# Sixteen of a tile's removals of found values move from VectorE to ScalarE and GpSimd, and the sort takes its pairs in turns

## The chip, the cores and the metric

The kernel runs on one core of one Trainium2 chip. The metric is the time of one execution on the device in microseconds. Three runs of the kernel before gave a median of 17405.56 us (17403.56 to 17408.1). The profile comes from a further execution of its own, which took 17402.34 us.

## The reference, cut to what matters

64 images of 3x224x224 are cut into patches and embedded in 192 features, with one class token each: 197 tokens an image, 12608 in all. One linear attention layer (no softmax) is added, and then a layer of experts, which is nearly all of the time:

```python
h = tok(x); h = h + attn(layernorm(h)); h = h + ffn(layernorm(h))
# ffn, for hidden_states of 192 features, 16 experts, K = 96:
y = moe_mlp(hidden_states, sg_w, su_w, sd_w)
for i in range(16):
    gate_feature = hidden_states * pe[i] @ gate_w + gate_b        # 192 values a token
    gate_weight, gate_idx = top_k(gate_feature, 96)               # sorted, with places
    gate_weight = softmax(gate_weight)
    gathered = take_along_axis(hidden_states, gate_idx)
    y = y + moe_mlp(gathered * gate_weight, eg_w[i], eu_w[i], ed_w[i])
```

and a layer norm and a small MLP on y. For each token and expert, the upper 96 of 192 values have to be found in order, with their places.

## The kernel before, in words

`phase_a` makes the first two images. `phase_b` runs over 99 tiles of 128 tokens; its body number k has three generations of tiles in it. VectorE (DVE) sorts tile k. TensorE (PE), ScalarE (ACT) and GpSimd (POOL) gather for tile k-1 and finish tile k-2. While k is below 62 the same three engines also make one more image in each body (the attention of image k+2). There are so 61 bodies that sort, gather and make an image (1 to 61), 37 that sort and gather only (62 to 98), and bodies 0, 99 and 100 with less in them. The bodies are loops with one program for two tiles.

**The sort.** The 16 experts lie in the tile `g` (128x16x192) as eight pairs. One step is `sort_round(parity, pair, r)` for both experts of a pair: `max` (L1502) takes the eight greatest values into `w`, `max_index` (L1505) their places into `idx`, and, but for the last of the 12 rounds, `match_replace` (L1516) puts the lowest number in their place in `g`. 96 steps make a tile: pair 0 with its 12 rounds, then pair 1, and so on. 88 of them have a removal for the two experts.

**The gather.** The other engines work in 48 rounds a body (16 for each of three parts of 512 places) in an order written out by hand; each engine runs its own instructions strictly in that order. A round r of the gather:

- PE: `broadcast(r)` (L927, L928) into `pair`, which has one buffer and waits for the mark of round r-1; `candidates(r-1)` (L940); `accumulate(r-3)` (L953), which waits for `kept` of r-3; `down` (L1001) of the block begun three rounds before; `hidden` (L989), the first products of a block of experts, in rounds 3, 5, 7 ... 17, then 23, 25, 27, 29, 31, 33, 41, 43, 45 and 47; then stages of the image, and gate products of the next tile (L915) in some rounds.
- ACT: `mark(r)` (L1187), which waits for the broadcast; `copy_candidates(r-1)` (L1193); for a block its two activations (L1291, L1292), which wait for `hidden`; stages of the image; copies of the gates into `g` (L1161). At round 2 the 16 exponentials of the softmax (L1284).
- POOL: `split_index` in some rounds (L1362, L1365, L1367: the digits of 512 places), `keep(r-1)` (L1392: candidates times marks, waits for the copy of r-1; PE's accumulate waits for it), normalising (L1373) in rounds 11, 13, 15, 17, weighing (L1382) in 19, 35 and 48, `activate` (L1387) for a block. With an image, `norm_rows` (L1405) at rounds 7 and 31.

The hand-written constants place the uses of the one bank `p_misc` (`X_ROUND`, `GATE_ROUNDS`) and the work on the places (`FLOAT_ROUNDS`, `SPLIT_ROUNDS`, `CAST_ROUNDS`). DVE starts a body with `nmax` (L1480), for which ACT's first instruction of the body waits, and makes three small reciprocals at fixed steps (`sort_step`), of which L1491 is the one that the norm of tile k-2 waits for. SP issues the DMAs that place the digits (`place_terms`), load and store.

## Time and profile before

| | |
|---|---|
| median of the runs | 17405.56 us |
| profiled execution | 17402.34 us |
| its span | 17400.5 us |
| DVE busy | 16954.1 us (97%) |
| PE busy | 15135.9 us (87%) |
| ACT busy | 11916.2 us (68%) |
| POOL busy | 9411.8 us (54%) |
| mean granted clock of PE | 0.949 of full speed |

Busy time is that of each engine's own instructions, and idle time is what is left of the span. An instruction's row gives where it is in the code, what it writes and reads, how often it ran and how long one took. Instructions of one engine can overlap by some tenths of a microsecond, so that the time from start to start says more than the mean duration.

### The profile page before, as it was taken

The numbers are of one execution on the slowest core, as the hardware profiler recorded it, in microseconds if no ns is written. First come the engines' busy times: TensorE is split into PE (matmuls) and PEld (weight loads), VectorE is DVE, ScalarE is ACT, GpSimd is POOL, SyncE is SP. The second block draws the span as 40 slices with busy tenths as digits, with TensorE's granted clock in tenths as the row PEclk, the third lists the DMA queues.
The fourth block names the chain that finished last, engine by engine and source line by source line (L and its number), as shares of the span: only waits on it lengthen the run. The fifth ranks groups of instructions, "written<-read, shape, count | busy, mean of one in ns | idle before, by whom it ended". The sixth has DMA issues, their size and how long they took to land.

```text
span 17400.5 us, 331481 instructions
## 1 busy us (share of the span) xinstructions
PE 15135.9 (87%) x67368; PEld 8978.9 (52%) x67368; DVE 16954.1 (97%) x92582; ACT 11916.2 (68%) x21908; POOL 9411.8 (54%) x9182
## 2 busy tenths in 40 slices
PE   5898988888888898988888889888888888888888
PEld 3555555555555555555555555544454445454545
DVE  7999999999999999999999999999999999999996
ACT  3777777777777777777777777666666666666666
POOL 2555555555555555555555555555555555555555
PEclk7999999999999999999999999999999999999999
DMA  1000000000000000000000000000000000000000
GB/s 42 18 22 19 22 19 22 19 21 19 22 19 21 19 22 19 21 19 21 19 20 20 21 19 20 13 14 14 13 14 15 12 15 12 15 12 15 13 15 11
DMA packets 750830, 317.39 MB, mean 18 GB/s; under 512 B 583923, under 2 KB 663635, under 8 KB 748179
## 3 DMA queue, kind: packets, MB, share of 16 engines
q1 hardware_dynamic: 748371, 291.80, 7.9%
q14 instruction: 1794, 14.70, 0.3%
q8 instruction: 665, 10.90, 0.3%
HBM read 91.59 MB, written 44.14 MB: 8 GB/s over the span
## 4 chain that ended last, share of the span: by engine, by line
PE 41%; DVE 39%; ACT 9%; issue 6%; POOL 4%; ACTq 0%; POOLq 0%; DVEq 0%; DMA 0%; another core or an unknown queue 0%
DVE idx L1505 14%; DVE g L1516 13%; PE acc L953 11%; DVE w L1502 11%; PE p_cand L940 7%; PE p_h L989 4%; PE p_y L1001 4%; PE p_misc L915 3%; PE pair L927 3%; PE pair L928 3%; ACT marks L1187 2%; ACT w L1284 2%; PE p_misc L1037 2%; POOL squares L1362 1%; POOL squares L1365 1%
## 5 line engine op out<-in xcount | busy, mean ns | idle before, releaser
L1392 POOL TENSOR_TENSOR cand<-marks,cand 128x512 f32<-128x512 bf16 x4728 | 5483.4, 1162 | 6168.5 <-ACT cand L1193 6162.6
L1505 DVE FIND_INDEX8 idx<-w,g 128x8 uint16<-128x192 f32 x19008 | 6457.3, 352 | 0.0
L1187 ACT ACTIVATE marks<-pair,slot_bias 128x1024 bf16<-128x1024 f32 x4728 | 5248.7, 1110 | 1145.1 <-PE pair L928 1134.3
L1516 DVE MATCH_REPLACE8 g<-w,g 128x192 f32<-128x192 f32 x17424 | 5838.9, 343 | 0.0
L1502 DVE MAX8 w<-g 128x8 f32<-128x192 f32 x19008 | 5790.8, 346 | 0.0
L953 PE MATMUL acc<-cand,gather 128*128 128x512 f32 x9456 | 4898.4, 601 | 588.4 <-ACT gat L1199 303.0
L940 PE MATMUL p_cand<-marks,xbd 128*128 128x512 bf16 x14184 | 3950.1, 388 | 0.0
L1193 ACT ACTIVATE cand<-p_cand 128x512 f32<-128x512 f32 x4728 | 2799.2, 592 | 14.5 <-PE p_cand L940 14.4
L953 PEld LDWEIGHTS acc<-cand,gather 128*128 128x128 f32 x9456 | 1786.8, 193 | 1450.4 <-POOL cand L1392 436.6
L927 PE MATMUL pair<-terms,pick 128*128 128x512 bf16 x4728 | 1859.9, 393 | 630.5 <-ACT marks L1187 522.0
L940 PEld LDWEIGHTS p_cand<-marks,xbd 128*128 128x128 bf16 x14184 | 1407.0, 99 | 1764.6 <-issue 173.1
L915 PE MATMUL p_misc<-gatew,xt 96*128 96x384 f32 (+1 forms) x3196 | 1327.6, 542 | 751.5 <-ACT gwt L1207 694.9
L989 PEld LDWEIGHTS p_h<-gwt,w_gu 96*96 96x96 f32 x12672 | 1557.8, 163 | 802.0 <-issue 793.4
L928 PE MATMUL pair<-terms,pick 128*128 128x512 bf16 x4728 | 1844.5, 390 | 0.0
L989 PE MATMUL p_h<-gwt,w_gu 96*96 96x128 f32 x12672 | 1647.9, 273 | 6.5 <-ACT act L1292 5.1
L1001 PEld LDWEIGHTS p_y<-w_dn,act 96*128 96x128 f32 x6336 | 1124.2, 190 | 763.6 <-issue 732.2
L1387 POOL TENSOR_TENSOR act<-act 96x256 f32<-96x256 f32 x1782 | 1289.7, 724 | 385.7 <-ACT act L1292 385.4
L1291 ACT ACTIVATE act<-p_h 96x256 f32<-96x256 f32 x1782 | 675.6, 379 | 1171.1 <-PE p_h L989 1008.5
L1505 DVE MATCH_VALUE_LOAD idx<-w,g 128x8 f32 x19008 | 1382.6, 73 | 0.0
L1516 DVE MATCH_VALUE_LOAD g<-w,g 128x8 f32 x17424 | 1337.8, 77 | 0.0
L1001 PE MATMUL p_y<-w_dn,act 96*128 96x192 f32 x6336 | 1296.1, 326 | 1.8 <-POOL act L1387 1.8
L915 PEld LDWEIGHTS p_misc<-gatew,xt 96*128 96x128 f32 (+1 forms) x3196 | 638.3, 209 | 1086.0 <-ACT gwt L1207 715.8
(154 smaller groups left out, 12463.9 us busy)
## 6 DMA issues: line engine op xcount, KB each, us to landing
terms<-digits SPq DMA_DIRECT2D x594, 128.0 KB, 2.3
terms<-squares SPq DMA_DIRECT2D x594, 128.0 KB, 2.3
xbd<-parts_scratch SPq DMA_DIRECT2D x4752, 3.0 KB
patches_b<-in_patches SPq DMA_DIRECT2D x62, 591.0 KB, 4.2
xin<-x_scratch SPq DMA_DIRECT2D x100, 96.0 KB, 1.9
xsh<-x_scratch SPq DMA_DIRECT2D x99, 96.0 KB, 1.9
h1t<-h_scratch SPq DMA_DIRECT2D x99, 96.0 KB, 2.0
out_rows<-res SPq DMA_DIRECT2D x99, 96.0 KB, 1.7
```

The source lines that it names most:

```text
L915: mm = nc.tensor.matmul(p_misc[:, 0:2 * D], xt[0:HALF + f, f, :], gatew[0:HALF + f, f, 2 * q * D:2 * (q + 1) * D], start=f == 0, stop=f == 1)
L927: nc.tensor.matmul(pair[:, 0, :], pick[:, grp, :], terms[c][:, half, 0, :], start=True, stop=True)
L940: mm = nc.tensor.matmul(p_cand[:, u % 2, :], xbd[:, m, u % n].rearrange("p a b -> p (a b)"), marks[u % RING][:, 0, :], start=m == 0, stop= ...
L953: nc.tensor.matmul(acc[:, :], gather[:, first:first + 128], cand[u % DEEP][:], start=grp == 0, stop=grp == last).then_inc(s_acc, 1)
L989: mm = nc.tensor.matmul(p_h[0:HALF, m * 128:(m + 1) * 128], w_gu[:, e, m * HALF:(m + 1) * HALF], gwt[(e // BATCH) % 2][:, e % BATCH, :], s ...
L1001: mm = nc.tensor.matmul(p_y[:, 0:D], act_s[b % 2][:, 0, f * 128:(f + 1) * 128], wd, start=b == 0 and f == 0, stop=b == BLOCKS - 1 and f == 1)
L1187: nc.scalar.activation(marks[u % RING][:], pair[:], ACT.Relu, bias=slot_bias[:], scale=-1.0).then_inc(s_hot, 1)
L1193: nc.scalar.activation(cand[u % DEEP][:], p_cand[:, u % 2, :], ACT.Copy).then_inc(s_cs, 1)
L1392: nc.gpsimd.tensor_tensor(cand[u % DEEP][:], marks[u % RING][:, 1, :], cand[u % DEEP][:], ALU.mult).then_inc(s_kept, 1)
L1502: nc.vector.max(tops[i], feats[i]).then_inc(s_sort, 1)
L1505: op = nc.vector.max_index(idx[:, 2 * pair + i, 8 * r:8 * r + 8], tops[i], feats[i])
L1516: nc.vector.match_replace(feats[i], tops[i], feats[i], LOWEST).then_inc(s_sort, 1)
```

## The change

Rounds 3 and 7 of each pair (16 steps of 96) no longer end with `match_replace`. The pairs are sorted in turns of four rounds: pairs 0, 1, 2, 3 with rounds 0 to 3, the same with rounds 4 to 7 and 8 to 11, then pairs 4 to 7 likewise. For each of the 16 removals (`KILLS`) ACT compares the values with the eighth found (`compare`, two `Sign` and one `Identity`), and POOL makes of it what is added to `g` (`remove`, four instructions in three dependent steps; values equal to the eighth are told apart by their place). They stand in rounds 3, 5, ... 17 and 27, 29, ... 41, and DVE waits for them when the pair's turn comes again, 12 steps after the removal was offered. The work on the places moves: part 0 in rounds 25, 26, 28 of its own body, parts 1 and 2 in rounds 0 to 8 of the next. The gate products go to other rounds, and the ring of candidates has four buffers for six.

```diff
-DEEP = 6
+DEEP = 4
-X_ROUND, EXP_ROUND, SHARED_ROUND = 5, 2, 18
-GATE_ROUNDS = [8, 14, 20, 26, 32, 38, 44, 3]
+X_ROUND, EXP_ROUND, SHARED_ROUND = 10, 2, 18
+GATE_ROUNDS = [20, 23, 26, 28, 3, 4, 6, 7]
-PART_PAIRS, FOUND_ROUND = [3, 6], 2
-SPLIT_ROUNDS = [22, 40]
-FLOAT_ROUNDS = [21, 39]
-CAST_ROUNDS, LAST_CAST_ROUND = [24, 42], 2
+STREAMS = [[0, 4], [1, 5], [2, 6], [3, 7]]
+RUN = 4
+ORDER = [(pairs[s // ROUNDS], s % ROUNDS + j) for s in range(0, 2 * ROUNDS, RUN) for pairs in STREAMS for j in range(RUN)]
+KILLS = [(pair, r) for pair, r in ORDER if r % RUN == RUN - 1 and r < ROUNDS - 1]
+KILL_ROUNDS = [2 * (ORDER.index(kill) // RUN + 1) + 1 for kill in KILLS]
+LATE_FLOAT_ROUND, LATE_SPLIT_ROUNDS, LATE_CAST_ROUNDS = 5, [1, 6], [3, 8]
+FLOAT_ROUND, SPLIT_ROUND, CAST_ROUND = 25, 26, 28
...
                     if gathers(k):
-                        place_terms(k - 1, PARTS - 1)
+                        place_terms(k - 1, 1)
+                        place_terms(k - 1, 2)
...
+                def compare(k, parity, n):
+
+                    pair, r = KILLS[n]
+                    act.wait_ge(s_offer, len(KILLS) * k + n + 1)
+                    wait(act, s_lost, len(KILLS) * k + n)
+                    for i in range(2):
+                        nc.scalar.activation(below[:, i, :], g[:, 2 * pair + i, :], ACT.Sign, scale=-1.0,
+                                             bias=w[parity][:, 2 * pair + i, 8 * r + 7:8 * r + 8])
+                    nc.scalar.activation(limit[:], idx[:, 2 * pair:2 * pair + 2, 8 * r + 7], ACT.Identity,
+                                         scale=1.0 / WIDE, bias=half_place[:]).then_inc(s_below, 1)
...
+                            if r in KILL_ROUNDS:
+                                compare(k, parity, KILL_ROUNDS.index(r))
                             if r == X_ROUND:
                                 copy_xt(k)
...
+                    def remove(n):
+
+                        pair, _ = KILLS[n]
+                        both = slice(2 * pair, 2 * pair + 2)
+                        wait(pool, s_kill, n)
+                        pool.wait_ge(s_below, len(KILLS) * k + n + 1)
+                        nc.gpsimd.tensor_tensor(fate[:], below[:], place[:].unsqueeze(1).to_broadcast([128, 2, D]),
+                                                ALU.add).then_inc(s_fate, 1)
+                        pool.wait_ge(s_fate, len(KILLS) * k + n + 1)
+                        pool.sem_inc(s_held, 1)
+                        for i in range(2):
+                            op = nc.gpsimd.tensor_scalar(fate[:, i, :], fate[:, i, :], limit[:, i:i + 1], LOWEST,
+                                                         ALU.is_lt, ALU.mult)
+                        op.then_inc(s_lost, 1)
+                        pool.wait_ge(s_lost, len(KILLS) * k + n + 1)
+                        nc.gpsimd.tensor_tensor(g[:, both, :], g[:, both, :], fate[:], ALU.add).then_inc(s_kill, 1)
...
+                        if gathers(k) and u in LATE_SPLIT_ROUNDS:
+                            split_index(k - 1, 1 + LATE_SPLIT_ROUNDS.index(u))
+                        if sorts(k) and u == SPLIT_ROUND:
+                            split_index(k, 0)
+                        if sorts(k) and u in KILL_ROUNDS:
+                            remove(KILL_ROUNDS.index(u))
                         if gathers(k):
                             if 1 <= u < PARTS * groups_of(k) + 1:
                                 keep(u - 1)
...
-                        if r:
-
-                            dve.wait_ge(s_sort, incs - 1 + i)
+                        if (pair, r - 1) in KILLS:
+
+                            dve.wait_ge(s_kill, KILLS.index((pair, r - 1)) + 1)
+                        elif r:
+
+                            dve.wait_ge(s_sort, done["replaced", pair, i])
...
                     for i in range(2):
-                        if r < ROUNDS - 1:
+                        if r < ROUNDS - 1 and (pair, r) not in KILLS:
                             nc.vector.match_replace(feats[i], tops[i], feats[i], LOWEST).then_inc(s_sort, 1)
```

## Rows read from the trace of the kernel before

**Rows 1.** The page: busy time of the engines, share of the span, instructions.

```profile
PE 15135.9 (87%) x67368; PEld 8978.9 (52%) x67368; DVE 16954.1 (97%) x92582; ACT 11916.2 (68%) x21908; POOL 9411.8 (54%) x9182
```

**Rows 2.** Stretches: one body with an image and one without; the columns are in the first line.

```profile
core 0: us, PE busy (x) PEld busy (x) DVE busy (x) ACT busy (x) POOL busy (x), PEclk, DMA share, GB/s
6364.60:6538.90 174.30, 157.56 (x715) 94.65 (x714) 171.18 (x935) 124.75 (x233) 99.26 (x100) 0.97 0.09 20
12608.50:12782.00 173.50, 147.99 (x638) 85.46 (x638) 170.86 (x934) 114.01 (x204) 90.76 (x84) 0.92 0.07 14
```

**Rows 3.** The line L1480 (nmax), in a stretch with images and one without.

```profile
L1480 DVE TENSOR_SCALAR nmax<-w x32: 174/240/329, 3754.4 to 9150.6; 128x16 f32<-128x16 f32 x32
...
L1480 DVE TENSOR_SCALAR nmax<-w x32: 174/175/176, 11574.2 to 16917.7; 128x16 f32<-128x16 f32 x32
```

**Rows 4.** Who waited for whom: total us, times, longest; the whole span.

```profile
DVE nmax L1480 <- remote: 114.6, 45, 2.8
...
DVE rdev_i L1545 <- ACT dev_i L1231: 62.0, 57, 1.6
```

**Rows 5.** The same view, from 11700 to 17300 us alone (no images).

```profile
ACT digits L1172 <- DVE nmax L1480: 260.4, 33, 9.6
...
PE p_misc L1009 <- POOL yn L1452: 151.2, 32, 5.1
```

**Rows 6.** DVE in order of time, one step of the sort: start, us, instruction.

```profile
9007.62 0.60 DVE L1502 MAX8 w<-g 128x8 f32<-128x192 f32 x2
...
9008.80 0.07 DVE L1516 MATCH_VALUE_LOAD g<-w,g 128x8 f32 x1
...
9009.45 0.60 DVE L1502 MAX8 w<-g 128x8 f32<-128x192 f32 x2
```

**Rows 7.** Groups of instructions by line: count, busy us, mean ns, idle before.

```profile
L1387 POOL TENSOR_TENSOR act<-act 96x256 f32<-96x256 f32 x1782 | 1289.7, 724 | 385.7 <-ACT act L1292 385.4
...
L1365 POOL TENSOR_SCALAR squares<-squares 128x512 f32<-128x512 f32 x297 | 574.6, 1935 | 56.5 <-POOL squares L1362 56.5
...
L1382 POOL TENSOR_TENSOR w<-gat,w 128x512 f32<-128x512 f32 x297 | 377.1, 1270 | 203.0 <-ACT gat L1199 203.0
...
L1373 POOL TENSOR_TENSOR w<-w,rtotal 128x384 f32<-128x384 f32 x396 | 326.6, 825 | 0.0
...
L1284 ACT ACT_TABLE_LOAD x99 | 127.0, 1283 | 1.8
...
L1452 POOL TENSOR_SCALAR yn<-y,ynmu,rstd_b 128x192 f32<-128x192 f32 x99 | 49.4, 499 | 293.8 <-DVE rstd_b L1491 293.8
...
L1319 ACT ACTIVATE yn<-y,ynmu 128x192 f32<-128x192 f32 x99 | 44.3, 448 | 0.4 <-POOL ynmu L1446 0.4
...
L1231 ACT ACTIVATE dev_i<-ssq_i,eps_i 99x2 f32<-99x2 f32 x124 | 36.7, 296 | 1.5
```

**Rows 8.** All engines in order of time, one round with a block.

```profile
12656.35 1.02 PE L953 MATMUL acc<-cand,gather 128*128 128x512 f32 x2
...
12656.92 0.59 ACT L1193 ACTIVATE cand<-p_cand 128x512 f32<-128x512 f32 x1
...
12657.65 1.16 POOL L1392 TENSOR_TENSOR cand<-marks,cand 128x512 f32<-128x512 bf16 x1 [1.34 <-ACT cand L1193]
...
12658.29 0.38 ACT L1291 ACTIVATE act<-p_h 96x256 f32<-96x256 f32 x1 [0.78 <-PE p_h L989]
...
12658.83 1.11 ACT L1187 ACTIVATE marks<-pair,slot_bias 128x1024 bf16<-128x1024 f32 x1
```

**Rows 9.** Line L1187 (marks), rounds 4 to 18, without and with an image.

```profile
L1187 ACT ACTIVATE marks<-pair,slot_bias x15: 1107/1109/1115, 12629.3 to 12670.9; 128x1024 bf16<-128x1024 f32 x15
...
L1187 ACT ACTIVATE marks<-pair,slot_bias x15: 1104/1113/1115, 6393.1 to 6437.2; 128x1024 bf16<-128x1024 f32 x15
```

**Rows 10.** Line L1187 (marks), rounds 28 to 42, without and with an image.

```profile
L1187 ACT ACTIVATE marks<-pair,slot_bias x15: 1104/1113/1116, 12703.2 to 12751.4; 128x1024 bf16<-128x1024 f32 x15
...
L1187 ACT ACTIVATE marks<-pair,slot_bias x15: 1096/1113/1117, 6475.9 to 6517.1; 128x1024 bf16<-128x1024 f32 x15
```

More of the change, by code:

```diff
@@ L118, in exists @@
         return True
-    if name == "gate" and q == GATES - 1:
+    if name == "gate" and q >= EARLY_GATES:
         return 1 <= k < TILES
@@ L125, in exists, with after_run @@
     return k >= 2
-PART_PAIRS, FOUND_ROUND = [3, 6], 2
-SPLIT_ROUNDS = [22, 40]
-FLOAT_ROUNDS = [21, 39]
-CAST_ROUNDS, LAST_CAST_ROUND = [24, 42], 2
-SORT_INCS = 2 * 2 * ROUNDS * (E // 2)
+STREAMS = [[0, 4], [1, 5], [2, 6], [3, 7]]
[3 more added lines that the diff above has]
+KILL_ROUNDS = [2 * (ORDER.index(kill) // RUN + 1) + 1 for kill in KILLS]
+def after_run(pairs, place):
+    return (max(ORDER.index((pair, ROUNDS - 1)) for pair in pairs) // RUN + 1) * RUN + place
+EARLY_GATES = GATES // 2
+FREED_STEPS = [after_run([pair], 1) for pair in range(EARLY_GATES)]
+FOUND_STEP = after_run([0, 1, 2], 2)
+LATE_FLOAT_ROUND, LATE_SPLIT_ROUNDS, LATE_CAST_ROUNDS = 5, [1, 6], [3, 8]
+FLOAT_ROUND, SPLIT_ROUND, CAST_ROUND = 25, 26, 28
+SORT_INCS = 2 * 2 * ROUNDS * (E // 2) - 2 * len(KILLS)
 SPLIT = 3
@@ L568, in phase_b @@
         gat = sb("gat", [128, WIDE])
+        below = sb("below", [128, 2, D], BF16)
+        fate = sb("fate", [128, 2, D])
+        place = sb("place", [128, D])
+        limit = sb("limit", [128, 2])
+        half_place = sb("half_place", [128, 1])
         act_s = [sb(f"act{b}", [HALF, 2, 2 * 128]) for b in range(2)]
@@ L698, in phase_b @@
             raw_w = cand[3][0:HALF, 0:2 * D]
[L699 to L700 removed]
+            pe_l = cand[2][0:E, D:2 * D]
+            pe_t = cand[1][0:HALF, 2 * E:4 * E]
             with nc.Block() as block:
@@ L704, in _ @@
                     sp.dma_start(pos_w, t["pos_w"]).then_inc(s_pe, 16)
+                    sp.dma_start(place[:], t["place"]).then_inc(s_pe, 16)
                     sp.dma_start(posT[0:HALF, :], t["posT"]).then_inc(s_pe, 16)
@@ L1491, in norm_reciprocal, with sort_round @@
                     nc.vector.reciprocal(rstd[:], sd[:]).then_inc(s_rs, 1)
-                def sort_round(parity, pair, r):
-                    incs = 4 * (ROUNDS * pair + r)
+                def sort_round(parity, step, done):
+                    pair, r = ORDER[step]
                     feats = [g[:, 2 * pair + i, :] for i in range(2)]
                     tops = [w[parity][:, 2 * pair + i, 8 * r:8 * r + 8] for i in range(2)]
+                    best = []
                     for i in range(2):
-                        if r:
-                            dve.wait_ge(s_sort, incs - 1 + i)
+                        if (pair, r - 1) in KILLS:
+                            dve.wait_ge(s_kill, KILLS.index((pair, r - 1)) + 1)
+                        elif r:
+                            dve.wait_ge(s_sort, done["replaced", pair, i])
                         nc.vector.max(tops[i], feats[i]).then_inc(s_sort, 1)
+                        done["all"] += 1
+                        best.append(done["all"])
                     for i in range(2):
-                        dve.wait_ge(s_sort, incs + 1 + i)
+                        dve.wait_ge(s_sort, best[i])
                         op = nc.vector.max_index(idx[:, 2 * pair + i, 8 * r:8 * r + 8], tops[i], feats[i])
@@ L1507, in sort_round @@
                             op.then_inc(s_sort, 1)
-                        if r == FOUND_ROUND and i == 1 and pair in PART_PAIRS:
+                            done["all"] += 1
+                        elif i == 1 and (pair, r) in KILLS:
+                            op.then_inc(s_offer, 1)
+                        elif i == 1 and step in FREED_STEPS:
+                            op.then_inc(s_gf, 1)
+                        elif i == 1 and step == FOUND_STEP:
                             op.then_inc(s_found, 1)
-                        if r == 1 and i == 1 and pair:
-                            op.then_inc(s_gf, 1)
                     for i in range(2):
-                        if r < ROUNDS - 1:
+                        if r < ROUNDS - 1 and (pair, r) not in KILLS:
                             nc.vector.match_replace(feats[i], tops[i], feats[i], LOWEST).then_inc(s_sort, 1)
+                            done["all"] += 1
+                            done["replaced", pair, i] = done["all"]
                 def body(k, parity):
@@ L1523, in body @@
                         wait(dve, s_tp, E // BATCH * (k - 2) + 2)
-                        wait(dve, s_flt, PARTS * k - 1)
-                        dve.wait_ge(s_g, GATES * k + GATES // 2)
+                        wait(dve, s_flt, PARTS * (k - 1) + 1)
+                        dve.wait_ge(s_g, GATES * k + EARLY_GATES)
                         nc.vector.tensor_copy(carrier[:], eps[:])
+                    done = {"all": 0}
                     for step in range(ROUNDS * E // 2):
                         if sorts(k):
+                            if ORDER[step] == (2, 0):
+                                wait(dve, s_flt, PARTS * (k - 1) + 2)
+                                nc.vector.tensor_copy(carrier[:], eps[:])
                             if step == ROUNDS * E // 4:
@@ L1535, in body @@
                                 nc.vector.tensor_copy(carrier[:], eps[:])
-                            sort_round(parity, step // ROUNDS, step % ROUNDS)
+                            sort_round(parity, step, done)
                         if gathers(k):
@@ L1616 @@
         "gather": gather.astype(np.float32),
+        "place": np.repeat(np.arange(D, dtype=np.float32)[None] / WIDE, 128, axis=0),
         "slot_bias": (1.0 - slot * slot)[:, None],
```

42 lines of the change are left out of this document (22 added, 20 removed).

## The prediction

> **What bounds the kernel now.** I read the busy times first [rows 1]: DVE at 97% looks like the bound, PE has 87%. The next views correct that. A body with an image lasts (9150.6 - 3754.4) / 31 = 174.07 us, one without (16917.7 - 11574.2) / 31 = 172.37 us [rows 3]. DVE is busy 171.2 and 170.9 us in them [rows 2], and idles at two places only: 114.6 us in all at the turn of the loop, and 62.0 us for `dev_i` of the image [rows 4]. So with an image DVE waits about 1 us a body for ACT, and PE is busy 157.6 of 174.3 us: the chain of PE, ACT and POOL sets 174 us, and DVE hangs 1 or 2 us behind it. Without an image PE has 148.0 us, and it is the others that wait for DVE: ACT 260.4 / 33 = 7.9 us a body for `nmax`, PE 151.2 / 32 = 4.7 us for `yn`, which waited for DVE's reciprocal [rows 5]. There the gather alone would take 172.4 - 12.6 = 159.8 us.
>
> A faster DVE is therefore worth nothing in 61 bodies with an image and at most 12 us in 37 without one. What matters is what the change does to the gather.
>
> **What DVE gains.** One step lasts 9009.45 - 9007.62 = 1.83 us, its removal 9009.45 - 8.80 = 0.65 us [rows 6]. 16 times 0.65 = 10.4 us a body. A run of four steps with one removal less takes 4 x 1.83 - 0.65 = 6.67 us, 24 runs 160 us.
>
> **What one removal costs the others.** ACT: two Sign of 128x192, nearest row 448 ns, and an Identity of 128x2, nearest 296 ns [rows 7]: 1.19 us, less the overlap of neighbours (two activations of 0.38 take 0.54 us from 12658.29 to 12658.83 [rows 8]): 1.0 us. POOL: the first addition as L1373, same size, one operand broadcast: 0.83; two `tensor_scalar` of 192 elements: 0.50 each by L1452, whose scalars are both pointers, 1935 x 192 / 512 = 0.73 by L1365, whose scalars are constants; the form here is mixed, and I take 0.50, the row with the same size; the last addition, two f32 tensors, 1270 x 384 / 512 = 0.95 by L1382; two waits of POOL for itself, 56.5 / 297 = 0.19 each [rows 7]. Sum 3.2 us, up to 3.7. 16 of them are 51 us of POOL a body, which has 99 busy [rows 2]: it fits by the total. It does not by its place.
>
> By the GPSIMD Engine Reference of the Trainium skill (3, Performance versus the Vector engine) GpSimd needs about 2.6 cycles of 1.2 GHz for an element of two-input work, 1.8 at best for one input, and is the wrong engine for elementwise work. 384 elements give 0.83 us as L1373 has. As an estimate by that page the removal is 2 x 0.83 + 2 x 0.29 + 0.38 = 2.6 us, and the forecast would be 0.6 x 14 x 98, some 800 us, lower.
>
> **The loop that it closes.** In round r of the change `remove` stands ahead of `keep(r-1)` on POOL, and waits for `compare`, which ACT has behind the two activations of round r's block. PE's `accumulate(r-1)`, in round r+2, waits for that `keep`; behind it on PE stands `hidden` of round r+2, for which ACT's activations of round r+2 wait, behind which stands the next `compare`. In order of time, from one compare to the next:
>
> ACT to POOL 0.14 (copy ends 12657.51, keep starts 12657.65 [rows 8]); remove 3.2; keep 1.16; to PE 0.14, by the same hop; from the start of accumulate to the end of the activations 12658.83 - 12656.35 = 2.48 [rows 8]; compare 1.0. Sum 8.1 us for two rounds. It holds wherever the later round has a block: 5, 7, ... 17 (seven times), 29, 31, 33 and 41 (four times).
>
> **First stretch, marks 4 to 18.** Before 41.6 us without and 44.1 us with an image [rows 9], 6 us for two rounds. After: 7 x 8.1 = 56.7. In the interval from 5 to 7 POOL also has the split of part 2 (2 x 1.94 + 1.16 + 2 x 0.19 = 5.4): 0.14 + 3.2 + 1.16 + 0.72 (L1387) + 5.4 + 1.16 = 11.8, so 3.5 over 8.2; with an image `norm_rows` puts 1.0 more ahead of the next removal. The image's own stages stand on ACT ahead of `compare` in rounds 9, 15, 17; I add the 44.1 - 41.6 = 2.5 that they take now. Result 60.2 without (+18.6), 63.7 with an image (+19.6).
>
> **Second stretch, marks 28 to 42.** Before 48.2 us without an image, of which 4.7 is the wait for DVE, so 43.5; with it 41.2 [rows 10]. After: 4 x 8.1 = 32.4; the three intervals to 35, 37 and 39 are bounded by POOL at 0.14 + 3.2 + 2 x 1.16 = 5.7, plus one weighing (1.27) and one `activate` (0.72): 19.1. Sum 51.5: +8.0 and +10.3. In rounds 3 and 27, where no loop is yet closed, ACT's compare costs its 1.0 each: +2 (1.9 with the overlap).
>
> **Edits that I cost at nothing.** The gates leave rounds 8, 14, 32, 38, 44 for 4, 6, 7, 23, 28: PE and ACT have the same instructions; one at 23 comes, that of 44 goes, the others fall where PE waits for the loop. X goes from 5 to 10, under the same wait. Splits and casts are as many as before; the cast at 3 takes the place of that at 2 beside the exponentials. Four candidates' buffers: copy r-1 in round r needs accumulate r-5, issued in round r-2, so no wait; if POOL fell two rounds behind, it would be one more reason to stall, of the same stall. On SP the terms of part 2 now wait until ACT's cast of round 8, and the loads of `xsh`, `h1t` and the store stand behind; `xsh` is wanted in round 18 and `h1t` in round 34: covered by ten rounds. Broadcast 32 wants part 2. The late loads: one DMA of a place table, once.
>
> **DVE afterwards.** Kill 0 is made in round 3, kill 7 in round 17. DVE wants kill 7 before step 44, 11 x 6.67 = 73 us after `nmax`; the gather has it at 20.8 + 1 + 60 + 3.4 = 85 us without an image (mark 4 at 12629.3, 20.8 us after that body's `nmax` at 12608.5 [rows 2, 9]), so DVE idles 12 us and its gain is gone; behind that waiting `max` stands the whole rest of the sort. The other wait that is added, ACT's for DVE's offer, costs nothing: removal m is offered 6.67 (m+1) us after `nmax`, 53 us for the eighth, and asked for at 80 or later; behind it would stand gate copies and the next mark. DVE is late by less than the gather, and ACT waits for DVE no more: the 7.9 and 4.7 us go.
>
> **Sum.** Without an image: 18.6 + 1.9 + 8.0 - 7.9 - 4.7 = +15.9 us (188 us a body; DVE would need 160 + 2 for the turn + some 20 of waits). With an image: 19.6 + 1.9 + 10.3 = +31.8 us (206 us). 61 x 31.8 + 37 x 15.9 = 1940 + 588 = 2528; body 0, which gathers nothing, gives back 10. From the profiled execution's 17402, 3 us under the median of the runs: 17402 + 2518 = 19,920 us.
>
> Bounds for what no row shows: `tensor_scalar` at 0.73 and Sign at its full 0.448 give L = 8.7, 0.6 x 14 x 98 = +820; image stages and the split hidden after all give -3 to -7 a body, down to 19,300. PE at a lower granted clock, 0.92 now in the less busy body against 0.97 [rows 2], stretches the 2.48. Own range of the forecast: 19,300 to 20,900.
>
> **Rivals.**
> - *POOL's throughput alone.* If the compare does not wait behind the block, an interval is POOL's sum: 0.14 + 3.2 + 2 x 1.16 + 0.72 = 6.4, with a normalising of 0.83 (four of them) 7.2. First stretch 48.0 + 3.5 or 4.5: +9.9 or +8.4; second 19.1 + 4 x 6.4 = 44.7: +1.2 or +3.5. Without an image 9.9 + 1.9 + 1.2 - 12.6 = 0, with one +13.8, plus some 5 of the 99.3 - 90.8 = 8.5 us that POOL works more there [rows 2]: 17402 + 61 x 19 = 18,560. For it: POOL idles most before `keep` now. Against: the written order. 20 in 100.
> - *Faster: the cover holds and DVE is relieved.* Where DVE ends last (37 bodies), it loses 10.4 us, to 162, and the gather's 159.8 has room for it if `keep` may come a round late at no cost. With an image nothing. 17402 - 37 x 10.4 = 17,020 us. It decides from where keep(r-1) is done before PE wants it, some 4 us after the compare; 0.14 + 3.2 + 1.16 = 4.5 is over that, and the slack of later rounds cannot repay the next interval. 7 in 100.
> - *Sign costs table loads.* If Sign lies in another table than Silu, each compare brings two loads of 1.283 us [rows 7] into the loop: 2.57 x 14 to 16 = 36 to 41 a body, 98 bodies: some 23,500 us. Relu, Copy, Square and Identity need no load in this kernel; Sign isn't in it. 8 in 100. The Trainium skill (ScalarE: Activation LUTs, Table sets: the hidden batching unit) says that cheap functions (it names relu, copy, identity, abs) lie in every set.
> - *Both effects small, no change:* 3 in 100.
>
> **How the numbers follow.** The forecast has 62 in 100. The range 18,500 to 21,200 us takes in the forecast with its bounds and the first rival, and leaves out the table loads, the faster case and no change, 18 together. Faster by over 0.2% (about what a measurement of this kernel can tell): 0.07; within it 0.03; slower 0.90.
>
> **What would show it.** Bodies of about 206 and 188 us between two `nmax`; compares 8 us apart in rounds 3 to 17; PE idle before `accumulate`, ended by POOL's `keep`, in odd rounds; POOL idle before its first addition, ended by ACT's Identity; DVE waiting before `max` for POOL. Removals near 3.2 us. If compares stand 6.4 us apart, it is the first rival; if ACT's load count rises by some 3000, the third; if bodies without an image take 162 us, I was wrong about the loop.

## The result: 27.5% slower, on the forecast side and far outside its range

| | before | after |
|---|---|---|
| median | 17405.03 us | 22200.73 us |
| ratio | | 1.2751 (1.2729 to 1.2773) |
| DVE busy | 16954.1 us (97%) | 16094.0 us (72%) |
| PE busy | 15135.9 us (87%) | 17116.2 us (77%) |
| POOL busy | 9411.8 us (54%) | 15177.8 us (68%) |
| mean granted clock | 0.949 | 0.889 |

19,920 us were forecast with a range of 18,500 to 21,200. The page of the kernel after begins its list of groups so (columns as in [rows 7]):

```profile
L1566 DVE MAX8 w<-g 128x8 f32<-128x192 f32 x19008 | 5794.2, 346 | 4970.3 <-POOL g L1424 4969.8
L978 PE MATMUL acc<-cand,gather 128*128 128x512 f32 x9456 | 5663.4, 685 | 4024.6 <-POOL cand L1449 3890.5
L1449 POOL TENSOR_TENSOR cand<-marks,cand 128x512 f32<-128x512 bf16 x4728 | 5466.1, 1160 | 1469.5 <-ACT cand L1229 1469.2
...
L1415 POOL TENSOR_TENSOR fate<-below,place 128x384 f32<-128x384 bf16 x1584 | 1452.6, 917 | 3537.0 <-ACT limit L1207 3536.9
L1329 ACT ACTIVATE act<-p_h 96x256 f32<-96x256 f32 x1782 | 678.5, 381 | 4788.1 <-PE p_h L1014 4618.5
L1420 POOL TENSOR_SCALAR fate<-fate,limit 128x192 f32<-128x192 f32 x3168 | 2909.2, 929 | 328.6 <-POOL fate L1415 328.6
...
L1424 POOL TENSOR_TENSOR g<-g,fate 128x384 f32<-128x384 f32 x1584 | 1572.2, 993 | 132.2
```

The greatest idle times are new. The `max` of DVE, which waited for nobody, waits 4970 us for POOL's removal (L1424). PE's `accumulate` (L978) waits 3890 us for `keep` (L1449), and ACT's activations (L1329) 4618 us for the products behind it. POOL's own 3537 us before `fate` ended with ACT's compare. That is the ring of waits that the prediction named, and no engine is full. The line of `nmax`, with images and without (as [rows 3]):

```profile
L1540 DVE TENSOR_SCALAR nmax<-w x24: 174/175/176, 3909.7 to 9177.6; 128x16 f32<-128x16 f32 x24
...
L1540 DVE TENSOR_SCALAR nmax<-w x32: 174/175/925, 14639.2 to 21204.9; 128x16 f32<-128x16 f32 x32
```

(9177.6 - 3909.7) / 23 = 229.0 us and (21204.9 - 14639.2) / 31 = 211.8 us, where 206 and 188 were forecast. One ring of it without an image, in order of time (start, us, instruction, idle before it in brackets; DVE and the block's second activation are left out):

```profile
16411.27 0.29 ACT L1207 ACTIVATE limit<-idx,half_place 128x2 f32<-128x2 uint16 x1
...
16411.63 0.92 POOL L1415 TENSOR_TENSOR fate<-below,place 128x384 f32<-128x384 bf16 x1 [3.57 <-ACT limit L1207]
...
16412.75 1.83 POOL L1420 TENSOR_SCALAR fate<-fate,limit 128x192 f32<-128x192 f32 x2 [0.21 <-POOL fate L1415]
...
16414.67 0.99 POOL L1424 TENSOR_TENSOR g<-g,fate 128x384 f32<-128x384 f32 x1
16415.62 1.16 POOL L1449 TENSOR_TENSOR cand<-marks,cand 128x512 f32<-128x512 bf16 x1
...
16416.83 2.07 PE L978 MATMUL acc<-cand,gather 128*128 128x512 f32 x2 [2.97 <-POOL cand L1449]
...
16420.46 0.38 ACT L1329 ACTIVATE act<-p_h 96x256 f32<-96x256 f32 x1 [5.60 <-PE p_h L1014]
...
16421.00 0.79 ACT L1205 ACTIVATE below<-g,w 128x192 bf16<-128x192 f32 x2
...
16421.69 0.29 ACT L1207 ACTIVATE limit<-idx,half_place 128x2 f32<-128x2 uint16 x1
...
16422.06 0.92 POOL L1415 TENSOR_TENSOR fate<-below,place 128x384 f32<-128x384 bf16 x1 [2.70 <-ACT limit L1207]
```

and one in which TensorE was not slowed, with an image (a round in which products for the next tile's gates fill part of TensorE's wait):

```profile
8423.47 0.92 POOL L1415 TENSOR_TENSOR fate<-below,place 128x384 f32<-128x384 bf16 x1 [0.53 <-ACT limit L1207]
...
8424.60 1.85 POOL L1420 TENSOR_SCALAR fate<-fate,limit 128x192 f32<-128x192 f32 x2 [0.21 <-POOL fate L1415]
...
8426.53 0.99 POOL L1424 TENSOR_TENSOR g<-g,fate 128x384 f32<-128x384 f32 x1
...
8428.70 1.12 PE L978 MATMUL acc<-cand,gather 128*128 128x512 f32 x2 [1.55 <-POOL cand L1449]
...
8430.74 0.38 ACT L1329 ACTIVATE act<-p_h 96x256 f32<-96x256 f32 x1 [1.08 <-PE p_h L1014]
...
8432.34 0.92 POOL L1415 TENSOR_TENSOR fate<-below,place 128x384 f32<-128x384 bf16 x1 [1.40 <-ACT limit L1207]
```

From the start of one removal to that of the next 16422.06 - 16411.63 = 10.43 us and 8432.34 - 8423.47 = 8.87 us; the prediction had 8.1. The two differ in one place: from the start of `accumulate` to the block's activation 16420.46 - 16416.83 = 3.63 us against 8430.74 - 8428.70 = 2.04. In both, POOL has 0.9 us for each `tensor_scalar` (L1420, two in 1.85), where 0.50 were taken. The granted clock, in the second ring first, then in the first ring before its `accumulate` and from there to the activation (columns as in [rows 2]; the clock stands behind POOL's two numbers):

```profile
8424.60:8430.70 6.10, 4.55 (x23) 2.56 (x22) 4.25 (x24) 5.01 (x7) 6.02 (x7) 1.00 0.37 86
...
16413.00:16416.80 3.80, 0.86 (x4) 0.20 (x2) 1.10 (x6) 1.64 (x3) 3.72 (x5) 0.98 0.00 0
16416.80:16420.40 3.60, 3.57 (x11) 2.42 (x12) 3.60 (x21) 0.00 (x0) 2.56 (x3) 0.54 0.00 0
```

In the first ring TensorE does nothing from 16413.86 to 16416.83 (the 2.97 us in brackets) and has then 0.54 of its full clock, near 1.2 GHz, while it works on what the ring waits for.

### The profile page after: what moved, and what is told of

It is laid out like the page before. It is cut to its first block, busy times and chain, and to the rows that moved or that the text cites. A ratio compares the mean times of both kernels' runs of the same rounds, so it can differ in the third digit from the quotient of the medians.

```text
span 22205.6 us, 341095 instructions
## 1 busy us (share of the span) xinstructions
PE 17116.2 (77%) x66133; PEld 9700.1 (44%) x67356; DVE 16094.0 (72%) x86346; ACT 13341.6 (60%) x26657; POOL 15177.8 (68%) x15518
## 4 chain that ended last, share of the span: by engine, by line
PE 33%; POOL 33%; issue 16%; ACT 15%; POOLq 1%; DVE 1%; ACTq 0%; DMA 0%; DVEq 0%
PE acc L978 12%; POOL fate L1420 12%; POOL cand L1449 10%; PE p_h L1014 7%; POOL fate L1415 6%; PE p_cand L965 3%; ACT below L1205 3%; ACT w L1322 2%; ACT marks L1223 2%; PE p_y L1026 2%; PE p_misc L940 2%; PE pair L953 2%; ACT cand L1229 2%; PE p_misc L1062 2%; PE pair L952 1%
## 5 line engine op out<-in xcount | busy, mean ns | idle before, releaser
L978 PE MATMUL acc<-cand,gather 128*128 128x512 f32 x9456 | 5663.4, 685 | 4024.6 <-POOL cand L1449 3890.5
L1449 POOL TENSOR_TENSOR cand<-marks,cand 128x512 f32<-128x512 bf16 x4728 | 5466.1, 1160 | 1469.5 <-ACT cand L1229 1469.2
L1585 DVE MATCH_REPLACE8 g<-w,g 128x192 f32<-128x192 f32 x14256 | 4766.6, 341 | 0.0
L978 PEld LDWEIGHTS acc<-cand,gather 128*128 128x128 f32 x9456 | 1793.8, 208 | 5492.7 <-POOL cand L1449 4303.1
L965 PE MATMUL p_cand<-marks,xbd 128*128 128x512 bf16 x13882 | 4093.1, 403 | 15.3 <-issue 0.2
L1415 POOL TENSOR_TENSOR fate<-below,place 128x384 f32<-128x384 bf16 x1584 | 1452.6, 917 | 3537.0 <-ACT limit L1207 3536.9
L1329 ACT ACTIVATE act<-p_h 96x256 f32<-96x256 f32 x1782 | 678.5, 381 | 4788.1 <-PE p_h L1014 4618.5
L1420 POOL TENSOR_SCALAR fate<-fate,limit 128x192 f32<-128x192 f32 x3168 | 2909.2, 929 | 328.6 <-POOL fate L1415 328.6
L1014 PEld LDWEIGHTS p_h<-gwt,w_gu 96*96 96x96 f32 x12672 | 2074.6, 208 | 1109.3 <-issue 1100.7
L965 PEld LDWEIGHTS p_cand<-marks,xbd 128*128 128x128 bf16 x14184 | 1465.8, 103 | 1951.9 <-issue 485.2
L1014 PE MATMUL p_h<-gwt,w_gu 96*96 96x128 f32 x12672 | 2174.1, 329 | 6.5 <-ACT act L1330 5.1
L953 PE MATMUL pair<-terms,pick 128*128 128x512 bf16 x4726 | 1947.1, 412 | 106.4 <-issue 46.7
L952 PE MATMUL pair<-terms,pick 128*128 128x512 bf16 x3809 | 1571.8, 413 | 387.5 <-ACT marks L1223 280.0
L1424 POOL TENSOR_TENSOR g<-g,fate 128x384 f32<-128x384 f32 x1584 | 1572.2, 993 | 132.2
```

Of the source, the lines that this page charges most:

```text
L953: nc.tensor.matmul(pair[:, 1, :], pick[:, grp, :], terms[c][:, half, 1, :], start=True, stop=True)\
L965: mm = nc.tensor.matmul(p_cand[:, u % 2, :], xbd[:, m, u % n].rearrange("p a b -> p (a b)"), marks[u % RING][:, 0, :], start=m == 0, stop= ...
L978: nc.tensor.matmul(acc[:, :], gather[:, first:first + 128], cand[u % DEEP][:], start=grp == 0, stop=grp == last).then_inc(s_acc, 1)
L1014: mm = nc.tensor.matmul(p_h[0:HALF, m * 128:(m + 1) * 128], w_gu[:, e, m * HALF:(m + 1) * HALF], gwt[(e // BATCH) % 2][:, e % BATCH, :], s ...
L1415: nc.gpsimd.tensor_tensor(fate[:], below[:], place[:].unsqueeze(1).to_broadcast([128, 2, D]), ALU.add).then_inc(s_fate, 1)
L1420: op = nc.gpsimd.tensor_scalar(fate[:, i, :], fate[:, i, :], limit[:, i:i + 1], LOWEST, ALU.is_lt, ALU.mult)
```

## The experiments

The theory from here on: the gather sets the time by the ring compare, removal, `keep`, `accumulate`, `hidden`, activations, next compare. Rivals: VectorE's waiting sets it; ScalarE's added work does; the rearranged rounds cost a part. And two terms for the miss: the form of `tensor_scalar`, and TensorE's clock. Experiments 1, 9 and 10 were timed in several runs against the kernel before, the others in one run each; the four runs of the kernel after lie within 0.3% of each other, so differences of that size between single runs say nothing.

**1. All removals back on VectorE; the new order of pairs and rounds stays.**

```diff
-KILLS = [(pair, r) for pair, r in ORDER if r % RUN == RUN - 1 and r < ROUNDS - 1]
-KILL_ROUNDS = [2 * (ORDER.index(kill) // RUN + 1) + 1 for kill in KILLS]
+KILLS, KILL_ROUNDS = [], []
```

> The changed kernel with all 88 removals back on VectorE and nothing of the compare and the removal on ScalarE and GpSimd. The turns of the pairs, the rounds of the gates, splits and casts and the four candidate buffers stay. Theory of the loop (a removal ahead of keep on GpSimd delays TensorE, ScalarE and so the next compare): nearly all of the added 4800 us goes, 17,300 to 17,600 us. Theory of the rearranged rounds (the moved gates, splits and casts cost a good part, 7 and 4 us a body outside the two stretches): 17,800 to 18,100 us.

Measured 17326.65 us, ratio 0.9957 (0.9937 to 0.9977). So the whole loss is that of the removals, and the rest of the change is worth 0.4% by itself. The line of `nmax` with images, and who waited for it (total us, times, longest) in the whole span, from 3000 to 10000 us (images) and from 11500 to 17000 us (no images):

```profile
L1538 DVE TENSOR_SCALAR nmax<-w x32: 174/175/799, 3730.9 to 9078.6; 128x16 f32<-128x16 f32 x32
...
ACT digits L1196 <- DVE nmax L1538: 1008.5, 96, 79.1
...
ACT digits L1196 <- DVE nmax L1538: 221.8, 39, 8.5
...
ACT digits L1196 <- DVE nmax L1538: 492.4, 31, 17.4
```

(9078.6 - 3730.9) / 31 = 172.5 us in place of 174.1 [rows 3], and ACT waits for `nmax` in nearly every body: 221.8 / 39 = 5.7 us with an image and 492.4 / 31 = 15.9 us without. In the kernel before the gather set the time of a body with an image; with the gates, splits and casts where they are now (and four buffers for six) it is done 5.7 us before the sort there too, after some 172.5 - 5.7 = 167 us. Which of these moves did it was not tried.

**2. The removal behind `keep`.** In GpSimd's round it moves from ahead of `keep` to the end.

```diff
-                        if sorts(k) and u in KILL_ROUNDS:
-                            remove(KILL_ROUNDS.index(u))
                         if gathers(k):
...
                         for b in blocks_at(k, u):
                             activate(b)
+                        if sorts(k) and u in KILL_ROUNDS:
+                            remove(KILL_ROUNDS.index(u))
```

> The changed kernel with GpSimd's removal at the end of its round, behind keep, normalising, weighing and activate, in place of ahead of them. Theory of the loop: the loop is open, two rounds are bound by GpSimd's sum of 0.2 + 4.05 + 2 x 1.16 + 0.72 = 7.3 us (8.1 with a normalising) in place of 8.9 to 10.5; some 210 us a body with an image and 188 without, 20,000 to 20,600 us. Rival (VectorE's wait for the removal sets the time): the removal comes later than before, so 22,200 us or more.

Measured 19425.97 us, 2775 us less by a change of order alone, and some 570 below the least that was expected. The rival falls: POOL comes to the same removal later in its order, and the time drops.

Of the 4796 us that were lost, 2099 over experiment 1 are still there with the ring open. Rounds 9 to 17 of a body without an image, from the start of one removal to that of the fourth behind it, here, and then from compare to compare in the kernel after (columns as in [rows 2]):

```profile
15861.10:15892.00 30.90, 26.22 (x115) 15.19 (x116) 27.71 (x149) 20.78 (x41) 29.69 (x33) 0.94 0.00 1
...
18094.90:18135.00 40.10, 29.22 (x108) 16.76 (x108) 28.27 (x152) 18.79 (x38) 29.00 (x31) 0.86 0.00 1
```

With the ring open POOL is busy 29.69 of 30.90 us, and two rounds take 30.9 / 4 = 7.7 us: here it is POOL's own sum that sets the time. In the kernel after, the same work (29.00 us) takes 40.1, 10.0 us for two rounds; this surplus is the ring's, with what the lower clock adds to it.

**3. The compare ahead of the block.** On ScalarE it stands right behind the mark; GpSimd's removal is where the change has it.

```diff
                             if r < n:
                                 mark(k, r)
+                        if sorts(k) and r in KILL_ROUNDS:
+                            compare(k, parity, KILL_ROUNDS.index(r))
...
-                            if r in KILL_ROUNDS:
-                                compare(k, parity, KILL_ROUNDS.index(r))
```

> The changed kernel with ScalarE's compare right behind the mark of its round in place of behind the block's activations; GpSimd's removal stays ahead of keep. Theory of the loop: it needs both places, so this opens it as well as the removal's move did; two rounds are bound by GpSimd's sum of 7.3 to 8.1 us, 19,300 to 20,300 us. Rival (only that keep comes 4 us late counts, wherever the compare stands): 22,000 us or more.

Measured 19495.74 us. Opening the ring at another link does the same as opening it at the first; the rival, that only the late `keep` counts, falls.

**4. VectorE waits for nobody.** Compare and removal run in full, on a constant and a spare tile, and VectorE makes all 88 removals itself.

```diff
-                        nc.scalar.activation(below[:, i, :], g[:, 2 * pair + i, :], ACT.Sign, scale=-1.0,
+                        nc.scalar.activation(below[:, i, :], place[:], ACT.Sign, scale=-1.0,
...
-                        nc.gpsimd.tensor_tensor(g[:, both, :], g[:, both, :], fate[:], ALU.add).then_inc(s_kill, 1)
+                        nc.gpsimd.tensor_tensor(spare[:], fate[:], fate[:], ALU.add).then_inc(s_kill, 1)
...
-                        if (pair, r - 1) in KILLS:
-                            dve.wait_ge(s_kill, KILLS.index((pair, r - 1)) + 1)
-                        elif r:
+                        if r:
...
-                        if r < ROUNDS - 1 and (pair, r) not in KILLS:
+                        if r < ROUNDS - 1:
```

> All of compare and removal run on ScalarE and GpSimd in their places and with their waits, but read a constant tile and write a spare one; VectorE makes all 88 removals itself and waits for nobody. Theory of the loop: the gather sets the time whether VectorE waits or not, 22,000 to 22,300 us. Rival (VectorE's 4970 us of waiting for the removals set the time): 17,400 us.

Measured 21851.7 us. VectorE's 4970 us of waiting are not the cause: without them 21851.7 - 17405.0 = 4447 of the 4796 us, 93% of the loss, are still there. It is somewhat under the band that was expected; the addition on the spare tile reads one tile twice and takes 0.83 us in place of 0.99:

```profile
L1425 POOL TENSOR_TENSOR spare<-fate 128x384 f32<-128x384 f32 x1584 | 1309.1, 826 | 131.9
```

0.17 x 16 x 98 = 266 us of the 349, as an estimate. What the remaining 83 are I did not settle.

**5. The compare alone.** As 4, but GpSimd removes nothing (`remove` is not called).

> ScalarE's 16 compares stay in their places (they read a constant tile), GpSimd removes nothing, VectorE makes all 88 removals and waits for nobody. Theory of the loop: the compare alone holds no keep; its 1.0 us behind a block's activations adds at most 16 us to the gather, which without an image has them to spare (172.4 us) and with one has not: 17,300 to 18,200 us. Rival (ScalarE's added work is the main cost): over 20,000 us.

Measured 17525.53 us, 199 us over experiment 1: ScalarE's added work is a small part. It falls on the bodies with an image:

```profile
L1537 DVE TENSOR_SCALAR nmax<-w x31: 175/1116/1268, 3784.9 to 9065.3; 128x16 f32<-128x16 f32 x31
```

(9065.3 - 3784.9) / 30 = 176.0 us, 3.5 more than in experiment 1, and 61 x 3.5 = 214.

**6. The form of `tensor_scalar`.** First the lowest number through a pointer, as the limit is:

```diff
-                            op = nc.gpsimd.tensor_scalar(fate[:, i, :], fate[:, i, :], limit[:, i:i + 1], LOWEST,
+                            op = nc.gpsimd.tensor_scalar(fate[:, i, :], fate[:, i, :], limit[:, i:i + 1], lowest[:],
```

> The changed kernel with the lowest number given to GpSimd's tensor_scalar through a pointer, as the limit is, and not as a constant. If the form with two pointers takes 0.50 us (as the norm's does) and not 0.93, each removal is 0.86 us shorter and the loop of 14 intervals with it: 22,200 - 98 x 14 x 0.86 = 21,000 us. If the cost is that of is_lt, the time of one stays 0.93 and the run at 22,200 us.

Measured 22299.9 us. Then another operation:

```diff
-                            op = nc.gpsimd.tensor_scalar(fate[:, i, :], fate[:, i, :], limit[:, i:i + 1], LOWEST,
-                                                         ALU.is_lt, ALU.mult)
+                            op = nc.gpsimd.tensor_scalar(fate[:, i, :], fate[:, i, :], limit[:, i:i + 1], -1.0,
+                                                         ALU.subtract, ALU.mult)
```

> The changed kernel with subtract in place of is_lt and -1 in place of the lowest number in GpSimd's tensor_scalar, so that nothing is removed and the places found are not the reference's; all waits and counts stay. If is_lt is what makes 0.93 us of a tensor_scalar of 192 elements, one takes 0.50 us, the removal 3.2 us as forecast and the run 22,200 - 98 x 14 x 0.86 = 21,000 us. If any form with these scalars takes 0.93, nothing changes.

Measured 22302.38 us; nothing is removed here, but all waits stand. Both of my guesses missed, so the next run had two forms side by side (it removes nothing right either):

```diff
-                        for i in range(2):
-                            op = nc.gpsimd.tensor_scalar(fate[:, i, :], fate[:, i, :], limit[:, i:i + 1], LOWEST,
-                                                         ALU.is_lt, ALU.mult)
+                        nc.gpsimd.tensor_scalar(fate[:, 0, :], fate[:, 0, :], limit[:, 0:1], half_place[:],
+                                                ALU.add, ALU.mult)
+                        op = nc.gpsimd.tensor_scalar(spare[:, 1, :], fate[:, 1, :], limit[:, 1:2], LOWEST,
+                                                     ALU.is_lt, ALU.mult)
```

> The changed kernel with the two tensor_scalar of a removal in two other forms, so that nothing right is removed for the first expert of a pair and nothing at all for the second: one with add and multiply and two pointers, in place (the operations of the norm, 0.50 us there); one with is_lt and multiply as in the change, but written to another tile than it reads. If the pair add and multiply is what the norm's row owes its 0.50 us to, the first takes 0.50 and the second 0.93. If writing in place costs, the second takes 0.50 and the first 0.93. If it is the first, each removal is 0.43 us shorter: 22,200 - 98 x 14 x 0.43 = 21,600 us.

Measured 21392.77 us, 808 less, where 600 were expected of one instruction that is 0.43 us shorter; the mean granted clock is 0.903 in place of 0.889, so a shorter removal seems to bring back some of the clock too. The `tensor_scalar` of the three runs among the groups by line, in this order: is_lt with two pointers; subtract with -1; the two forms of the last run:

```profile
L1422 POOL TENSOR_SCALAR fate<-fate,limit,lowest 128x192 f32<-128x192 f32 x3168 | 3156.9, 1005 | 337.2 <-POOL fate L1417 337.2
```

```profile
L1420 POOL TENSOR_SCALAR fate<-fate,limit 128x192 f32<-128x192 f32 x3168 | 2918.5, 933 | 328.6 <-POOL fate L1415 328.6
```

```profile
L1422 POOL TENSOR_SCALAR spare<-fate,limit 128x192 f32<-128x192 f32 x1584 | 1464.8, 925 | 24.2
...
L1420 POOL TENSOR_SCALAR fate<-fate,limit,half_place 128x192 f32<-128x192 f32 x1584 | 792.7, 500 | 337.2 <-POOL fate L1416 337.2
```

It is neither is_lt alone, nor the constant in place of a second pointer, nor the writing in place: `add, mult` takes 0.50 us for 192 elements, `is_lt, mult` 0.93 (1.01 with a second pointer) and `subtract, mult` 0.93. Whether `add, mult` keeps its 0.50 with a constant in place of the second pointer no run shows. The norm's row, from which the prediction took its 0.50, is one of `add, mult` with two pointers.

**7. TensorE's clock.** Ten products with a block of zeros of `gather`, added to the open sum, ahead of the wait, for 14 of the 16 removals (not where a part's sum begins).

```diff
+                    if sorts(k) and grp and u + 1 in KILL_ROUNDS:
+                        for _ in range(FILL):
+                            nc.tensor.matmul(acc[0:112, 0:128], gather[:, 0:112], ident[:], start=False, stop=False)
                     pe.wait_ge(s_kept, UNITS * (k - 1) + u + 1)
```

> The changed kernel with ten small products that add zero to acc (2.1 us at full clock), put on TensorE ahead of its wait for the keep that stands behind a removal: TensorE works where it stood still, and nothing else is changed. Theory of the clock (the standstills bring TensorE down to half clock, and then accumulate, hidden and their like take 3.6 us from the keep to the block's activation in place of 2.0): granted clock over 0.95, 1.6 us less in some eight intervals a body, 20,900 to 21,400 us. Rival (the clock costs nothing, since it falls where TensorE waits anyway): 22,200 us or, by the added work, more.

Measured 21343.13 us, 858 us less, with 27,440 rows of products more (each of 10 x 14 x 98 stands as two). The granted clock is 0.961 in place of 0.889. The wait for `keep` has fallen from 3890 to 1613 us, since TensorE now works there, and `accumulate` itself (L978 above, L982 here) takes 5109 us in place of 5663:

```profile
L979 PE MATMUL acc<-ident_b,gather 128*112 128x128 f32 x27440 | 3239.0, 274 | 0.0
...
L982 PE MATMUL acc<-cand,gather 128*128 128x512 f32 x9456 | 5109.3, 624 | 1716.0 <-POOL cand L1453 1613.2 <-ACT gat L1239 59.8
```

TensorE has more to do and the run is shorter: what counts is its clock and not its load.

**8. Both terms as the prediction had them.** `tensor_scalar` with `add, mult` and two pointers, and six products in the standstill; the ring as the change has it, though what it removes is not right.

> Both terms that the prediction had too small are put back to what it took: GpSimd's tensor_scalar with add and multiply and two pointers (0.50 us in place of 0.93, nothing right is removed), and TensorE filled with six small products that add zero in the standstill, to hold its clock. The loop as written stays. If these two are the whole of the miss, the run takes what was forecast, 19,920 us, within 300. If intervals or stretches were left out of the sum too (rounds 17 to 19 and 41 to 43 behind the last removal of each stretch, some 3 to 5 us a body each in the changed kernel), it takes 20,200 to 20,700 us.

Measured 20025.08 us; the forecast was 19,920. Its `nmax` with images and without:

```profile
L1544 DVE TENSOR_SCALAR nmax<-w x27: 174/176/745, 3758.7 to 9130.3; 128x16 f32<-128x16 f32 x27
...
L1544 DVE TENSOR_SCALAR nmax<-w x17: 175/320/592, 13793.8 to 16831.9; 128x16 f32<-128x16 f32 x17
```

(9130.3 - 3758.7) / 26 = 206.6 us and (16831.9 - 13793.8) / 16 = 189.9 us; forecast 206 and 188. The ring itself, in rounds 9 to 17 of the same body without an image: the kernel after, experiment 7 and this one:

```profile
L1207 ACT ACTIVATE limit<-idx,half_place x5: 287/288/288, 18094.9 to 18135.0; 128x2 f32<-128x2 uint16 x5
...
L1211 ACT ACTIVATE limit<-idx,half_place x5: 287/287/287, 17393.8 to 17429.2; 128x2 f32<-128x2 uint16 x5
...
L1211 ACT ACTIVATE limit<-idx,half_place x5: 287/287/289, 16322.2 to 16354.3; 128x2 f32<-128x2 uint16 x5
```

From one compare to the next 40.1 / 4 = 10.0 us, with TensorE filled 35.4 / 4 = 8.85, and with the faster form too 32.1 / 4 = 8.0; forecast 8.1. The last step, 0.83 us, is what two `tensor_scalar` of 0.50 in place of 0.93 make (0.86); ten or six filling products make no difference in it that shows. The two stretches of this body, rounds 3 to 17 and 27 to 41:

```profile
L1211 ACT ACTIVATE limit<-idx,half_place x8: 287/288/289, 16293.5 to 16354.3; 128x2 f32<-128x2 uint16 x8
...
L1211 ACT ACTIVATE limit<-idx,half_place x8: 287/288/302, 16387.9 to 16439.9; 128x2 f32<-128x2 uint16 x8
```

60.8 and 52.0 us, where 60.2 and 51.5 were forecast.

**9. Fewer removals.** Six of 16, in even rounds without a block, GpSimd's part at the end of the round.

```diff
+CHOSEN = {3: 8, 5: 12, 7: 16, 13: 28, 17: 38, 19: 42}
+KILLS = [ORDER[RUN * m + RUN - 1] for m in CHOSEN]
+KILL_ROUNDS = list(CHOSEN.values())
```

> The changed kernel with six removals in place of 16 on ScalarE and GpSimd, those of runs 3, 5, 7, 13, 17 and 19, in rounds 8, 12, 16, 28, 38 and 42, where no block's activations stand ahead of the compare, and with GpSimd's part at the end of the round; VectorE makes the other 82. With all removals on VectorE ScalarE waited 5.7 us a body with an image and some 20 without for VectorE's sort to end, so the gather has that to give. If it takes the six in its idle time: 6 x 0.65 = 3.9 us less in each of 98 bodies than the 17,327 us of that run, 16,950 us. If each removal still costs the gather its 4 us of GpSimd: 174 us with an image, 17,400 us or more.

Measured 17350.52 us, ratio to before 0.9963 (0.9948 to 0.9977): neither of the two. The bodies part company:

```profile
L1541 DVE TENSOR_SCALAR nmax<-w x31: 174/177/419, 3770.5 to 9051.2; 128x16 f32<-128x16 f32 x31
...
L1541 DVE TENSOR_SCALAR nmax<-w x19: 174/175/176, 13847.6 to 16880.7; 128x16 f32<-128x16 f32 x19
...
DVE w L1567 <- POOL g L1425: 120.7, 51, 8.2
```

(9051.2 - 3770.5) / 30 = 176.0 us with an image, 3.5 more than in experiment 1; (16880.7 - 13847.6) / 18 = 168.5 us without one, where 172.4 - 3.9 was expected. The last line (DVE's wait for the removals) is from 3700 to 9200 us, with images: there ACT does not wait for `nmax` once, and DVE waits for POOL's removals. The gather with an image went from some 167 us to 176.0, over 9 us for six removals, and had 5.7 to give; without an image it had 15.9. Relief of DVE counts where the gather has room for the work that it brings, and not elsewhere.

**10. Eight removals, in bodies without an image only.** `kills(k)` gives the list of a body, empty while an image is made; the counts on the semaphores follow it.

```diff
+CHOSEN = {3: 8, 4: 10, 6: 14, 7: 18, 13: 28, 15: 34, 17: 38, 19: 42}
...
+def kills(k):
+    return [] if with_image(k) or (isinstance(k, int) and k >= TILES) else KILLS
```

> All removals on VectorE in the bodies with an image, and in those without one eight of the 88 on ScalarE and GpSimd (runs 3, 4, 6, 7, 13, 15, 17, 19 in rounds 8, 10, 14, 18, 28, 34, 38, 42, GpSimd's part at the end of its round). Bodies with an image then keep their 172.6 us. With six removals a body without an image took 168.5 us in place of 172.4, and ScalarE still waited 8.7 us for VectorE there. If the gather still ends first with eight: 8 x 0.65 = 5.2 us less in 37 bodies, 17,327 - 192 = 17,135 us. If two more removals in neighbouring even rounds hold keep back: 168.5 us or more, 17,180 us and up.

Measured 17135.37 us, as expected for eight hidden removals; ratio to before 0.9846 (0.9832 to 0.9859), 1.5% less and well beyond the spread of the runs. This version computes the whole reference.

```profile
L1552 DVE TENSOR_SCALAR nmax<-w x19: 174/175/176, 13812.1 to 16822.4; 128x16 f32<-128x16 f32 x19
...
ACT digits L1208 <- DVE nmax L1552: 233.7, 32, 9.2
```

(16822.4 - 13812.1) / 18 = 167.2 us a body, and the wait for `nmax` (233.7 us in 32 of these bodies) says that DVE still ends last.

## Why the prediction was wrong

The direction and the mechanism were right, the size was not: +2518 us forecast, +4796 measured. Two terms of the ring's sum were too small: `tensor_scalar` at 0.50 us, measured 0.93, and the way from the start of `accumulate` to the end of the activations at 2.48 us, measured 16421.00 - 16416.83 = 4.17 in the ring with the lower clock.

- *What bounds the kernel; a faster DVE is worth nothing with an image.* Right of the kernel before as its rows have it, and not of the changed one. With all that was moved and nothing removed elsewhere (1) a body with an image is 1.5 us shorter, and the gather is done 5.7 us before the sort: there a faster DVE would have been worth something with an image too, had the removals cost the others nothing. The moved gates, splits and casts, costed at nothing, were a gain, hidden behind DVE.
- *The gain of DVE.* 0.65 us a removal was right: eight of them took 172.4 - 167.2 = 5.2 us off a body without an image (10). In the changed kernel none of it reached the time, since DVE waits 4970 us.
- *The ring, and who waits for whom.* Right in its links: opened at either of two places (experiments 2 and 3) it gives back 2700 us; without DVE's wait (4) it stands; with both terms put back (8) it takes 8.0 us, where 8.1 were forecast and the rows of the kernel after have 8.9 and 10.4. The first rival, POOL's sum alone with 6.4 to 7.2 us, is not what the kernel after does; but POOL's sum is what sets the time in rounds 9 to 17 once the ring is open, at 7.7 us with the true price of a removal (2), and 2099 of the 4796 us stay then.
- *The cost of a removal: the first step that failed.* "I take 0.50, the row with the same size". The row was of `add, mult` with two pointers; the form of the change takes 929 ns (L1420 above), beyond even the 0.73 that I gave as the upper bound from constants. The removal takes from 8423.47 to 8427.52 us, 4.05, and not 3.2. From 7 to 8 the time falls by 1318 us; the two also differ in the number of filling products, but the ring shortens by 0.83 us, which is the form's.
- *TensorE's clock: the second.* The prediction named it among its bounds and gave it no price, and the term that it stretches, 2.48 us, was read from a round in which TensorE did not stand. After the stand of 2.97 us the clock is at 0.54, and the term takes 4.17 us (to the start of the activation 3.63 in place of 2.04). The forecast 8.1 with 0.86 for the form and 1.69 for the clock would be 10.7 us, and that ring took 10.43. Filling the standstill gave 858 us back.
- *What is left.* With both terms as the prediction had them the run takes 20,025 us, 105 over the forecast. How the 2176 us in between divide is less sure: 858 and 1318 hold in this order. Without filling, 0.43 us off one of the two instructions gave 808 us and some of the clock (6), so with the form changed first its share would probably be greater; that was not tried. I left out that the last removal of each stretch also holds the next `keep` (the `accumulate` of rounds 19 and 43); in 8 it does not show: outside the two stretches that body takes 189.9 - 60.8 - 52.0 = 77.1 us, and the forecast had 188.3 - 60.2 - 51.5 = 76.6.
- *Rivals.* Sign brought no table load: 318, 123, 99 and 99 loads by line before and after. ACT's wait for `nmax` went, as forecast. Not forecast: DVE runs ahead of the gather by some 14 us, and then waits 460 us in all for the exponentials at its step 14; this should cost nothing, as DVE waits later in any case, but was not tried.

The GPSIMD Engine Reference of the Trainium skill (3, Performance versus the Vector engine) puts one-input work at 1.8 cycles of 1.2 GHz an element at best. This case's 0.50 us for 192 elements are 3.1, the 0.93 are 5.8, so the best case was no guide to the form here, and the 2.6 us a removal that the prediction estimated by it lay further off than its own 3.2; its warning against elementwise work on this engine stood: 4.05 us for what DVE does in 0.65 [rows 6].

## What to carry to other kernels

Work for a lightly loaded engine has to be judged by its place in that engine's order and not by the free share: look for a path from the end of the new instruction through the other engines' orders back to its own start, sum it, and compare it with the period; if it is longer, move one link to the far side of the instruction that the others wait for. Take the price of an operation from a row with the same pair of operations and the same kind of scalars, and not only the same size. Relieve an engine only in the stretches where it ends last by more than the moved work costs the others; here six removals gain without an image, where the gather had 15.9 us to spare, and lose with one, where it had 5.7.

## What the runs showed of the hardware

- GpSimd's `tensor_scalar` of 128x192 f32: `add, mult` with two pointers 500 ns, `is_lt, mult` and `subtract, mult` with a pointer and a constant 925 to 933 ns, `is_lt, mult` with two pointers 1005 ns.
- In the two rings shown TensorE stood 2.97 us before products that ran at 0.54 of its full clock (2.07 us for the two of `accumulate`), and 1.55 us before those that did not (1.12, clock 1.00). Products that add zero, put into the standstill, raised the mean granted clock from 0.889 to 0.961 and shortened the run by 3.9%.
- ScalarE's 3168 Sign activations, between Silu, Exp and Sqrt, brought no table load: 318, 123, 99 and 99 by line before and after.
